# Values of both key halves in one visit of TensorE, with a third buffer for probabilities, in a fused attention and mixture-of-experts kernel

## The diff under test

`values` takes both halves of a tile in one call, of four times two matmuls, and signals once. `probs` gets a third half (`probs_more`), and the halves of all tiles rotate through three buffers in place of two; an exponential waits for the visit that read its buffer last. The beats of all engines are given anew; TensorE has 170 beats in place of 173, and the warm-up groups hold 25 matmuls in place of 27 (24 more run ahead of them in both). The diff is cut to the entries of the table named here; nearly all others change by a few beats too.

```diff
--- before.py
+++ after.py
 EX_CHUNKS = NE // 2
 LAST_CHUNK = TILES * EX_CHUNKS - 1
 WIDE = 12
-KEEP_WARM = ((0, 5), (0, 1), (1, 10), (2, 1), (2, 5), (2, 2), (2, 2), (2, 1),)
+PROBS = 3
+KEEP_WARM = ((0, 1), (0, 3), (0, 2), (1, 9), (2, 4), (2, 2), (2, 2), (2, 1), (2, 1),)
...
-    "late_rest": (7,),
+    "late_rest": (20,),
...
-    "late_first": (12,),
+    "late_first": (39,),
...
-    "o_copy": (42, 52, 72, 88),
+    "o_copy": (43, 53, 70, 88),
...
-    "values": (64, 69, 80, 87, 101, 107, 125, 127),
+    "values": (69, 86, 105, 124),
...
-    "experts": (112, 120, 122, 124, 128, 132, 134, 137, 141, 142, 145, 147, 151, 154, 157, 159, 160),
+    "experts": (111, 119, 120, 122, 127, 128, 133, 135, 136, 138, 141, 145, 148, 149, 150, 154, 156),
...
-    "mix_turn": (135, 146, 156, 164),
+    "mix_turn": (134, 144, 153, 161),
...
-    "up": (165, 168, 169, 172),
+    "up": (162, 165, 166, 169),
...
@@ -251,6 +252,8 @@
         k_block = sb("k_block", [P, B, GROUPS_A_SLOT, SLOTS, T], F32R)
         v_aug = sb("v_aug", [P, B, NT, NG, 2 * DH])
         probs = sb("probs", [P, NT, NG, R * P])
+        probs_more = sb("probs_more", [P, NG, R * P])
+        probs_of = [probs[:, 0], probs[:, 1], probs_more]
         neg = sb("neg", [P, TILES, SLOTS, PAIRS])
         neg_max = sb("neg_max", [P, TILES, SLOTS, MAX_TERMS, PAIRS], F32R)
         max_T = sb("max_T", [SLOTS * MAX_TERMS * PAIRS, TILES, P], F32R)
@@ -732,13 +735,13 @@
                 i, c = divmod(m, ST_CHUNKS)
                 kt, grp = divmod(c, NG)
                 act.wait_ge(S["st_mm"], m + 1)
-                if grp == 0:
-                    wait(act, "pv_mm", 2 * (i - 1) + kt + 1)
+                if grp == 0 and NT * i + kt >= PROBS:
+                    act.wait_ge(S["pv_mm"], (NT * i + kt - PROBS) // NT + 1)
                 gi, slot = divmod(grp, SLOTS)
-                s_.activation(probs[:, kt, slot * GROUPS_A_SLOT + gi], ST_BANK[m % 2], ACT.Exp).then_inc(S["exp_ready"], 1)
+                s_.activation(probs_of[(NT * i + kt) % PROBS][:, slot * GROUPS_A_SLOT + gi], ST_BANK[m % 2], ACT.Exp).then_inc(S["exp_ready"], 1)
 
             def o_copy(i):
-                act.wait_ge(S["pv_mm"], 2 * i + 2)
+                act.wait_ge(S["pv_mm"], i + 1)
                 copy(o_sb[i], PV_BANK, "o_ready")
 
             def on_first(i):
@@ -1289,18 +1292,17 @@
                 t.matmul(ST_BANK[m % 2], k_block[:, s, gi, slot, kt * P:(kt + 1) * P], q_stack[:, i, R * gi:R * gi + R], start=True,
                          stop=True).then_inc(S["st_mm"], 1)
 
-            def values(n):
-                i, kt = divmod(n, NT)
+            def values(i):
                 s, q = seq(i)
                 pe.wait_ge(S["v_ready"], s + 1)
-                pe.wait_ge(S["exp_ready"], ST_CHUNKS * i + NG * (kt + 1))
-                if n == 0:
+                pe.wait_ge(S["exp_ready"], ST_CHUNKS * (i + 1))
+                if i == 0:
                     half1_done(pe, TILES - 1)
-                if kt == 0:
-                    wait(pe, "o_ready", i)
-                for grp in range(NG):
-                    last = t.matmul(PV_BANK[32 * grp:32 * grp + 32], v_aug[:, s, kt, grp], probs[:, kt, grp],
-                                    start=(kt == 0), stop=(kt == NT - 1))
+                wait(pe, "o_ready", i)
+                for kt in range(NT):
+                    for grp in range(NG):
+                        last = t.matmul(PV_BANK[32 * grp:32 * grp + 32], v_aug[:, s, kt, grp], probs_of[(NT * i + kt) % PROBS][:, grp],
+                                        start=(kt == 0), stop=(kt == NT - 1))
                 last.then_inc(S["pv_mm"], 1)
 
             def o_turn(i):
@@ -1457,8 +1459,8 @@
                     max_turn(n)
                 for m in due("scores_T", beat):
                     scores_T(m)
-                for n in due("values", beat):
-                    values(n)
+                for i in due("values", beat):
+                    values(i)
                 for i in due("o_turn", beat):
                     o_turn(i)
                 for i in due("on_turn", beat):
```

More of the change, by code:

```diff
@@ L73 @@
 WIDE = 12
-KEEP_WARM = ((0, 5), (0, 1), (1, 10), (2, 1), (2, 5), (2, 2), (2, 2), (2, 1),)
+PROBS = 3
+KEEP_WARM = ((0, 1), (0, 3), (0, 2), (1, 9), (2, 4), (2, 2), (2, 2), (2, 1), (2, 1),)
 AT = {
-    "experts_in": (0, 1, 2, 3),
+    "experts_in": (0, 1, 2, 6),
     "max_rows": (9, 10, 11),
-    "bias_wide": (4, 5, 6, 8),
-    "bias_row": (7,),
+    "bias_wide": (3, 4, 7, 8),
+    "bias_row": (5,),
     "store": (12, 13, 14, 15),
-    "root1": (0, 4),
-    "k_sum": (1, 5),
-    "k_rest": (2, 9),
+    "root1": (0, 8),
+    "k_sum": (1, 4),
+    "k_rest": (2, 6),
     "q_sum_late": (10, 13),
-    "q_rest": (3, 6, 12, 16),
-    "bias_terms": (8,),
-    "late_rest": (7,),
[L94 to L97, removed]
+    "q_rest": (3, 5, 12, 14),
+    "bias_terms": (7,),
+    "late_rest": (20,),
+    "experts_rest": (9, 11, 15, 17, 18, 19, 21, 23),
+    "down_pad": (16,),
+    "root2": (22, 24, 27, 31),
+    "routing": (25, 28, 30, 36),
     "weights": (26, 29, 33, 37),
@@ L101 @@
     "rope_copy": (4,),
[L102 to L111, removed]
-    "exp_chunk": (
-        23, 26, 27, 29, 31, 34, 35, 37, 39, 40, 43, 44, 47, 48, 50, 51, 53, 54, 56, 59, 61, 62, 63, 64, 66, 67,
-        70, 73, 75, 76, 78, 79),
-    "o_copy": (42, 52, 72, 88),
[L116 to L125, removed]
+    "center": (0, 1, 9, 13),
+    "x_first": (2, 3, 15, 17),
+    "k_first": (5, 11),
+    "k_slot0": (7, 21),
+    "k_slot1_late": (16,),
+    "q_first": (6, 10, 23, 29),
+    "q_half0": (8, 12, 27, 38),
+    "q_half1_late": (14, 32, 37),
+    "rows_copy": (20, 24),
+    "max_copy": (31, 49, 57),
+    "exp_chunk": (
+        25, 26, 28, 30, 33, 34, 35, 36, 41, 42, 44, 45, 46, 47, 50, 51, 54, 55, 58, 59, 61, 62, 63, 64, 66, 67,
+        72, 73, 74, 77, 79, 80),
+    "o_copy": (43, 53, 70, 88),
+    "on_first": (48, 60, 76, 92),
+    "apply_norm": (52, 69, 84, 97),
+    "z_taps": (56, 71, 85, 99),
+    "gate_tanh": (65, 78, 90, 102),
+    "u_first": (68, 81, 93, 106),
+    "route_tanh": (75, 89, 94, 110),
+    "expert_silu": (82, 83, 86, 87, 91, 96, 98, 100, 105, 107, 108, 111, 112, 115, 116, 117, 119),
+    "mix_first": (95, 104, 114, 123),
+    "square": (101, 109, 118, 124),
+    "h_first": (103, 113, 121, 126),
     "gelu": (120, 122, 125, 127),
-    "late_first": (12,),
-    "experts_first": (17, 19, 41, 45),
-    "ln1_stats": (0, 9),
+    "late_first": (39,),
+    "experts_first": (18, 19, 22, 40),
+    "ln1_stats": (0, 10),
     "mask_cast": (1,),
@@ L132 @@
     "alive_rows": (4,),
[L133 to L139, removed]
-    "maxima": (
[L141 to L153, removed]
+    "scale": (5, 21),
+    "rope_k": (6, 13),
+    "v_copy": (3, 16),
+    "k_slot1": (11,),
+    "rope_q": (7, 9, 27, 32),
+    "q_sum": (8, 12),
+    "q_half1": (14,),
+    "maxima": (
+        15, 17, 18, 19, 20, 22, 23, 24, 25, 28, 29, 30, 31, 33, 34, 35, 37, 38, 39, 40, 41, 42, 43, 44, 45, 46,
+        49, 50, 52, 53, 54, 55),
@@ L154 @@
+    "negate": (26, 36, 48, 56),
+    "normalise": (47, 57, 64, 78),
+    "add_stats": (51, 60, 68, 84),
+    "conv": (59, 65, 75, 92),
+    "silu_residual": (61, 67, 79, 97),
+    "u_rest": (62, 69, 85, 101),
+    "top_two": (63, 72, 83, 103),
+    "expert_bias": (66, 70, 73, 74, 80, 86, 88, 90, 94, 95, 98, 104),
+    "mix": (71, 76, 77, 81, 82, 89, 91, 93, 100, 102, 106, 107, 108, 110, 111, 113, 114),
+    "mix_rest": (87, 99, 109),
+    "scale_h": (96, 105, 112, 116),
     "result": (115, 117, 118, 119),
-    "scale_norm_w": (43,),
@@ L156 @@
-    "rope_turn": (4,),
-    "mask_turn": (3,),
+    "scale_norm_w": (58,),
+    "rope_turn": (8,),
+    "mask_turn": (5,),
     "count_keys": (7,),
[L159 to L164, removed]
-    "scores": (
-        15, 17, 19, 21, 23, 25, 28, 30, 32, 33, 38, 40, 43, 45, 47, 49, 51, 53, 57, 59, 61, 63, 66, 68, 70, 73,
-        76, 78, 83, 85, 88, 90),
-    "keep_warm": (1, 6, 10, 16, 18, 20, 27, 34),
@@ L169 @@
-    "rows_turn": (35, 37),
-    "max_turn": (54, 74, 96),
-    "scores_T": (
-        39, 42, 44, 48, 50, 55, 56, 62, 65, 67, 71, 72, 77, 79, 82, 84, 89, 91, 93, 94, 98, 100, 102, 103, 105,
-        106, 108, 111, 113, 115, 117, 118),
-    "values": (64, 69, 80, 87, 101, 107, 125, 127),
[L175 to L180, removed]
@@ L181 @@
-    "experts": (112, 120, 122, 124, 128, 132, 134, 137, 141, 142, 145, 147, 151, 154, 157, 159, 160),
-    "mix_base": (138, 148, 152, 162),
-    "mix_turn": (135, 146, 156, 164),
-    "mix_out": (140, 149, 158, 166),
-    "h_turn": (144, 153, 163, 170),
-    "down": (155, 161, 167, 171),
-    "up": (165, 168, 169, 172),
+    "kv": (4, 13),
+    "x_turn": (0, 2, 27, 32),
+    "q_proj": (9, 10, 35, 39),
+    "k_turn": (12, 30),
+    "q_turn_a": (14, 21, 47, 64),
+    "q_turn_b": (15, 25, 51, 63),
@@ new lines @@
+    "scores": (
+        16, 18, 20, 22, 24, 26, 29, 31, 34, 36, 37, 40, 42, 44, 45, 49, 52, 54, 57, 58, 60, 62, 65, 66, 71, 72,
```

(21 more changed lines are left out.)

## What the kernel has to compute

```python
x = x + cross_attention(layernorm(x), ctx, masks)   # 16 heads, 4 key/value groups, d_k = 16, rope
#   scores = Q K^T / 4, masked; probs = softmax(scores) over 256 keys; out = probs V; out @ w_out
x = x + ffn(layernorm(x))
#   x1 = x + silu(pointwise(depthwise_conv(x)))
#   top 2 of 8 experts by a router; combined = sum of rw[e] * silu(x1 @ expert_w[e] + expert_b[e])
#   h = rmsnorm(x1 + combined @ out_w + out_b) * norm_w
#   h + gelu(h @ down + b) @ up + b
```

## Baseline

| | before |
|---|---|
| time, median of 3 runs | 108.97 us (108.79 to 109.05) |
| time of the profiled execution | 108.99 us |
| its span, slowest core (of 106.3 to 107.2) | 107.2 us |
| busy: PE / DVE / ACT / POOL | 99.1 / 78.3 / 65.9 / 46.8 us |
| chain that ended last: PE / DVE / DMA / ACT | 72% / 8% / 6% / 6% |
| values, matmuls in the trace (line 1302) | x64, mean 605 ns, in eight groups of 8 |
| maxima (line 949) | x32, mean 687 ns |
| exponentials (line 738) | x32, mean 594 ns |
| warm-up matmuls (line 1232) | x51 |

### One profiled run, no edit

How to read it: one execution, slowest core, us unless ns; L and a number is a source line. 1 busy time by engine, 2 the same in 40 slices (tenths; PEclk the granted TensorE clock), 3 DMA queues, 4 the chain that set the end, 5 groups by cost and what they waited for, 6 DMA issues and landing times.

```text
span 107.2 us, 1884 instructions; the slowest of 8 cores (106.3 to 107.2 us)
## 1 busy us (share of the span) xinstructions
PE 99.1 (92%) x575; PEld 72.6 (68%) x575; DVE 78.3 (73%) x197; ACT 65.9 (61%) x143; POOL 46.8 (44%) x103
## 2 busy tenths in 40 slices
PE   5999979999899999999999999999999999996860
PEld 4658855786484446556588854888888888984630
DVE  4706899999898796827466689988998994873131
ACT  0441364697997996797998938433763374465320
POOL 6970694439975197301223060055067045040540
PEclk9999999999999999999999999999999999999997
DMA  2999889710510000000000000000000000000121
GB/s 39 235 255 328 205 252 312 271 43 0 149 58 6 3 6 6 0 1 5 0 0 6 0 0 0 0 0 3 6 0 0 0 0 0 0 0 0 55 98 49
DMA packets 3749, 6.41 MB, mean 60 GB/s; under 512 B 956, under 2 KB 1948, under 8 KB 3740
## 3 DMA queue, kind: packets, MB, share of 16 engines
q1 hardware_dynamic: 3292, 5.64, 17.5%
q10 hardware_dynamic: 448, 0.66, 2.6%
HBM read 5.69 MB, written 0.52 MB: 58 GB/s over the span
## 4 chain that ended last, share of the span: by engine, by line
PE 72%; DVE 8%; DMA 6%; ACT 6%; issue 3%; POOL 2%; ACTq 0%; DVEq 0%
PE bank L1125 8%; PE bank L1126 8%; PE bank L1127 8%; PE bank L1302 7%; PE bank L1289 6%; PE bank L1254 6%; DMA ctx_T<-in_ctx_T 6%; PE bank L1136 5%; PE bank L1342 4%; PE bank L1327 3%; PE bank L1206 2%; PE bank L1187 2%; DVE neg L949 2%; PE bank L1131 2%; DVE front L929 1%
## 5 line engine op out<-in xcount | busy, mean ns | idle before, releaser
L949 DVE TENSOR_REDUCE neg<-bank 128x2 f32<-128x512 f32 x32 | 21.0, 687 | 2.6 <-PE bank L1254 2.4
L738 ACT ACTIVATE probs<-bank 128x512 f32<-128x512 f32 x32 | 17.8, 594 | 1.2 <-PE bank L1289 1.1
L1125 PE MATMUL bank<-w_hi,q_tok 128*128 128x512 f32 (+1 forms) x40 | 16.1, 402 | 0.1
L1254 PE MATMUL bank<-k_block,q_stack 128*128 128x512 f32 x32 | 14.4, 454 | 0.9 <-DVE k_block L919 0.5
L1127 PE MATMUL bank<-w_hi,q_tok 128*128 128x512 f32 (+1 forms) x40 | 14.7, 368 | 0.0
L1126 PE MATMUL bank<-w_lo,q_tok 128*128 128x512 f32 (+1 forms) x40 | 14.7, 367 | 0.0
L1036 DVE SCALAR_TENSOR_TENSOR raw<-raw,rw 128x256 f32<-128x256 f32 x28 | 13.5, 482 | 0.9
L1289 PE MATMUL bank<-q_stack,k_block 128*128 128x512 f32 x32 | 13.4, 444 | 0.4 <-ACT q_stack L659 0.3
L583 POOL TENSOR_TENSOR w_lo<-raw,w_hi 128x512 fp32r<-128x512 f32 x8 | 10.1, 1288 | 3.5 <-ACT w_hi L659 3.5
L1232 PE MATMUL bank<-warm 128*128 128x256 bf16 x51 | 9.8, 347 | 1.1 <-POOL warm L517 1.1
L778 ACT ACTIVATE raw<-raw 128x512 f32<-128x512 f32 x12 | 7.5, 630 | 5.1 <-DVE raw L1020 5.0
(11 more groups left out here) (145 smaller groups left out, 213.4 us busy)
## 6 DMA issues: line engine op xcount, KB each, us to landing
raw<-in_w_experts SPq DMA_DIRECT2D x4, 512.0 KB, 13.9
raw<-in_w_late SPq DMA_DIRECT2D x1, 840.0 KB, 9.0
x<-in_x_tok SPq DMA_DIRECT2D x2, 256.0 KB, 5.4
ctx_T<-in_ctx_T ACTq DMA_DIRECT2D x2, 256.0 KB, 6.8
ctx_T<-in_biases SPq DMA_DIRECT2D x2, 256.0 KB, 8.3
k_tok<-in_biases SPq DMA_DIRECT2D x2, 256.0 KB, 3.7
out_y<-probs SPq DMA_DIRECT2D x4, 128.0 KB, 1.7
raw<-in_w_q SPq DMA_DIRECT2D x1, 256.0 KB, 6.3
```

Source lines behind the costliest of these rows:

```text
L738: s_.activation(probs[:, kt, slot * GROUPS_A_SLOT + gi], ST_BANK[m % 2], ACT.Exp).then_inc(S["exp_ready"], 1)
L949: v.tensor_reduce(neg[:, i, :, c], S_BANK[n % 2].rearrange("p (r n) -> p r n", r=SLOTS), axis=AX.X, op=ALU.max, negate=True).then_inc(S["m ...
L1125: t.matmul(dst, l_hi, r_hi, start=start, stop=False)
L1254: t.matmul(S_BANK[n % 2], q_stack[:, i, c], k_block[:, s, c // R].rearrange("p a n -> p (a n)"), start=True, stop=True).then_inc(S["s_mm"], 1)
```

## A guess before measuring

TensorE was taken to bound the attention part, busy 10.00 of 10.00 us, with 72% of the chain. 108.97 - 1.2 = 107.8 us, a little taken back for lost slack, gave 108.0 us, range 106.9 to 109.2.

## Timing with the edit

The kernel now needs 2.5% more time.

The changed kernel is slower: 111.83 us (median of 5 runs, 111.39 to 112.01) against 108.97 us, a ratio of 1.0252 with a 95% interval of 1.0221 to 1.0282. By the ratio that is 2.8 us more, where 1.0 us less was forecast.

The account below looks back on a forecast made before the run.

Parts of the forecast that it names:

- The price of a visit: TensorE, attention part: entering and leaving the 128*32 form costs 0.20 + 0.11 = 0.31 us; four fewer save 1.2 us.
- That the whole price comes off the end: TensorE before 95 us: whatever shortens its stream, here by 1.2 us, comes off the end nearly in full.
- That the new orders cost nothing, within half a microsecond: Beats of all engines: new orders priced at zero, with a spread of about half a microsecond.
- That the third buffer and the merged visits bring no new wait: At the merged visits: ScalarE may run a half ahead, visits stand beats behind their last exponentials; no new wait seen.
- The way to a slower kernel that was named: Merged visit holds TensorE 2.0 us, starves engines; TensorE waits 0.5 us per tile; about 109.9 us; chance of slower 0.22.

## Looking back

### Why the prediction was wrong

**What set the outcome.** The main cause is that the eight passes of each tile's first visit cost almost nothing where they stood, and are paid in full where merging puts them. TensorE would have waited at the old place anyway: for the DMA with the next tile's maxima, for an exponential, for normalised rows. With the old orders kept and only the visits merged (and the third buffer), the kernel took 111.32 us, a ratio of 1.0201, where the changed kernel has 1.0252. Leaving the first visits out altogether brought only 0.7 us (108.41 us, a ratio of 0.9932), whereas making the second visits twice as long cost 3.4 us (112.45 us, a ratio of 1.0311).

This is shown under the old orders. In the changed kernel, with its new orders, it is in part argued. Only one of the four long waits stands there as such: 0.63 us in the third tile, for an exponential. TensorE's records show 1.5 us idle between 20 and 70 us, against 0.8 before and 2.8 with merged visits and old orders. But records hide short waits. An estimate from the starts alone (each distance between two starts less the shortest that the same two kinds of matmul have in any of these traces, pairs within a visit left out) gives 6.5 us lost between 20 and 70 us before, 9.1 with merged visits and old orders and 9.2 in the changed kernel. So it too loses about 2.7 us to waits of TensorE in this stretch, spread over many short ones; which of them the first visits would have covered is not shown.

**The price of a visit: right in size, not in its parts.** The prediction took 0.31 us for entering and leaving the 128*32 form of the values' matmuls, 1.2 us for four visits saved, and took the sixteen passes at twice 1.00 us. Its 0.20 us for entering were read at the first visit of the kernel, where the matmul ahead starts 0.43 us before it. That one visit also waits for a copy of ScalarE into `q_stack`: it starts 0.14 us behind its end in the kernel before (32.12 + 0.60, then 32.86 on core 4) as in the one with longer second visits (31.90 + 0.60, then 32.64), and in the one with new orders and split visits the row of the first visit names that copy. Ahead of other visits the distance is 0.32 us, so entering and leaving cost about 0.09 + 0.10 us. What makes up for it is that the sixteen passes take 1.86 us and not 2.00. Together that is again 0.3 us a tile: two errors of 0.1 us that cancel, which is luck. The Trainium skill, page "TensorEngine Tiling (Array Packing)", section "Key Properties", says that a change of tiling mode drains TensorE; the gaps of 0.32 to 0.34 us beside a visit, against 0.23 us between neighbouring scores, agree with it.

**That the whole price comes off the end: this step failed.** The prediction said that "what shortens TensorE's stream before 95 us should come off the end nearly in full", because TensorE was busy 10.00 of 10.00 us from 35 to 45 us and carried 72% of the chain. It priced the move of a first visit's eight passes at nothing. That TensorE was full was true of this order of the work, and only because the visits lay over its waits. In the trace of merged visits with old orders, taking out a first visit, which had held up what followed by 1.0 to 1.3 us, moved the matmul behind the wait forward by only 0.44, 0.37, 0.30 and 0.50 us, and up to the end of the longer second visit 0.86, 0.91, 1.09 and 0.86 us were lost again. The saving of 1.2 us is in these numbers; it is outweighed by the four waits that were laid open, 0.76, 0.66, 0.98 and 0.58 us, and 0.3 us at the scores behind them: 3.0 + 0.3 - 1.2 = 2.1 us.

**That the new orders cost nothing, within half a microsecond: about right, by luck.** The changed kernel (1.0252 of before) and merged visits under old orders (1.0201) differ by 0.5 us, with intervals that overlap. But the parts do not add up independently: with the visits split again, at places of my choice, the new orders took 114.66 us. Under them merging is worth 2.8 us, under the old ones it costs 2.3 us. Moving one `apply_norm` of ScalarE back to its old place brought no gain (112.35 us). Which of the new beats would have to change to fill the uncovered waits was not tried, and where the remaining 0.5 us comes from stays open.

**That the third buffer and the merged visits bring no new wait: right as far as it went.** The buffer added alone took 108.96 us, a ratio of 0.9998, and no row of a merged visit shows idle time ahead of it. The new waits are at the places that the first visits left, where the prediction did not look.

**The way to a slower kernel that was named: not what happened.** It said that a merged visit starves VectorE and ScalarE behind it, by 0.5 us a tile. Making the second visits as long as merged ones, with the first ones left in place, cost 0.85 us each, which is the length of the added passes and nothing on top.

### What to carry to other kernels

An engine that is 100% busy in a tuned order is not thereby the limit of what one piece of its work is worth: some pieces lie over waits that would show without them. Before moving a piece, look at what the instruction behind it waits for, and when that input was ready; the worth of the piece is what is left after that wait. If it matters, measure both ends: leave the piece out at its old place, and double it at the new one.

### What the runs showed of the hardware

The eight passes of a visit take 1.00 us when alone, and eight more behind them add 0.86 us (1.86 us for sixteen): 0.14 us of a visit is not passes. Idle time in TensorE's records is less than what an order loses: at 33.67 us in the kernel with merged visits and old orders the row reports 0.49 us idle, but the start came 0.99 us after the start ahead of it where 0.23 us is usual, so 0.76 us were lost. The difference of 0.27 us is the overlap: the matmul ahead is shown with 0.50 us, where the next could have started after 0.23 us. The Trainium skill, page "Perfetto Trace Analysis", section "Tensor Engine Instruction (MATMUL, LD_WEIGHTS)", says that the end of a matmul in the profile is estimated and not observed. No run here shows the true end, and starts are the safer thing to compare.
